# GpSimd waits for VectorE's normalisation in the last chunk of a Mamba and FFN kernel

## What was changed

In VectorE's table for the last chunk, norm 0 stands behind scan (4, 1) instead of scan (4, 2). In GpSimd's list of the last chunk, a wait follows std 0, for the four normalisations that VectorE does of it (`v_x1`); it stands ahead of the diagonal (diag 3) and of the drive for scans (5, 0) and (5, 1).

```diff
 DVE_LAST = {
     (2, 1): [("skip", 3)], (2, 2): [("clamp", 1)], (3, 1): [("r1", 0)], (3, 3): [("r1", 1)],
-    (4, 2): [("norm", 0)], (5, 3): [("gs", 0)], (6, 1): [("gs", 1)],
+    (4, 1): [("norm", 0)], (5, 3): [("gs", 0)], (6, 1): [("gs", 1)],
...
                 if what == "std" and (late if i else tail):
                     scale_and_shift(k + (-2 if i else -1), i)
+                if what == "std" and i == 0 and not head:
+                    eng.wait_ge(v_x1, (k + -1).count(4, 4))
                 if what == "first_diag":
```

## The computation

```python
# layer 1: selective scan
xz = einsum('bld,ed->ble', x, W_in);  xi, z = split(xz, 2)
u  = silu(causal_conv4(xi, conv_w) + conv_b)
dbl = einsum('blc,ec->ble', u, W_xproj)          # dt rank 16, B 16, C 16
dt = softplus(dbl[..., :16] @ W_dt.T + b_dt)
# for each token: h = h * exp(dt * A) + (dt * u) * B ;  y = sum over states of h * C
y  = (y + u * D_skip) * silu(z)
x1 = layernorm(x + y @ W_out.T)
# layer 2: gated FFN with integer weights / 127
h  = silu(x1 @ w_gate.T) * (x1 @ w_up.T)
out = layernorm(x1 + h @ w_down.T)
```

## The kernel as it stood

| what | before |
|---|---|
| median of three runs | 1813.12 us |
| the profiled execution's own time | 1811.88 us |
| its span in the profile | 1810.2 us |
| TensorE busy | 1738.4 us (96%) |
| VectorE busy | 1708.0 us (94%) |
| ScalarE busy | 1714.3 us (95%) |
| GpSimd busy | 1496.8 us (83%) |
| granted TensorE clock, mean | 0.992 |

### Its profile

One profiled execution on the slowest core, in us unless ns is written; L12 is line 12 of the kernel. 1 busy time (PEld: TensorE's weight loads), 2 busy tenths in 40 slices (PEclk: granted clock), 3 DMA queues, 4 the chain that ended last, 5 costly groups with the idle time before them and its releaser, 6 DMA issues.

```text
span 1810.2 us, 40427 instructions
## 1 busy us (share of the span) xinstructions
PE 1738.4 (96%) x15678; PEld 1214.1 (67%) x15678; DVE 1708.0 (94%) x2003; ACT 1714.3 (95%) x2907; POOL 1496.8 (83%) x852
## 2 busy tenths in 40 slices
PE   7779999999999999999999999999999999999897
PEld 3456676767667676676767667676676767667576
DVE  5989999999999999999999999999999999999974
ACT  6899999999999999999999999999999999999871
POOL 5887997979979797997979889797997979899750
PEclk9999999999999999999999999999999999999999
DMA  7040121304013040211304013030311304021000
GB/s 209 1 119 1 23 98 15 118 1 114 19 15 118 14 118 1 59 74 15 117 10 123 1 15 118 15 118 1 90 43 15 118 12 120 1 54 67 1 25 24
DMA packets 171487, 100.57 MB, mean 56 GB/s; under 512 B 139408, under 2 KB 157584, under 8 KB 163232
## 3 DMA queue, kind: packets, MB, share of 16 engines
q1 hardware_dynamic: 171296, 97.98, 18.9%
HBM read 88.52 MB, written 9.44 MB: 54 GB/s over the span
## 4 chain that ended last, share of the span: by engine, by line
PE 44%; ACT 28%; DVE 14%; issue 9%; POOL 4%; DMA 1%; SPq 0%; ACTq 0%; POOLq 0%; DVEq 0%
PE ring L1172 16%; PE tp L1151 13%; ACT decay L702 9%; ACT hT L709 8%; DVE h L913 7%; PE yb L1165 7%; PE ring L1264 4%; DVE acc L934 4%; POOL drive L568 3%; PE ring L1209 2%; ACT L739 2%; ACT acc L718 1%; ACT sz L739 1%; PE ring L1230 1%; ACT u L735 1%
## 5 line engine op out<-in xcount | busy, mean ns | idle before, releaser
L568 POOL TENSOR_TENSOR drive<-dtu,b_all 128x1024 f32<-128x1024 f32 x511 | 1217.1, 2417 | 9.7 <-DVE h L913 7.4
L702 ACT ACTIVATE decay<-dt,a_neg 128x512 f32<-128x512 f32 x1024 | 706.8, 718 | 9.5 <-DVE h L913 8.7
L1151 PEld LDWEIGHTS tp<-ident,h 128*128 128x128 f32 x4096 | 463.3, 141 | 251.4 <-issue 122.4
L913 DVE TENSOR_TENSOR_SCAN h<-decay,h,drive 128x512 f32<-128x512 f32 x512 | 620.8, 1268 | 8.7 <-ACT decay L702 4.5
L913 DVE TENSOR_TENSOR_SCAN h<-decay,drive 128x512 f32<-128x512 f32 x512 | 592.6, 1209 | 26.0 <-ACT decay L702 23.4
L709 ACT ACTIVATE hT<-tp 128x512 f32<-128x512 f32 x1024 | 596.8, 619 | 20.5 <-PE tp L1151 19.6
L1151 PE MATMUL tp<-ident,h 128*128 128x128 f32 x4096 | 564.2, 277 | 45.8 <-ACT hT L709 32.8
L1165 PE MATMUL yb<-hT,diag_c 128*32 128x128 f32 x8192 | 275.5, 277 | 6.5 <-ACT yt L730 5.3
L1165 PEld LDWEIGHTS yb<-hT,diag_c 128*32 128x32 f32 x8192 | 210.6, 110 | 82.0 <-issue 47.9
L1172 PE MATMUL ring<-xt,w_in 128*128 128x512 f32 x512 | 245.1, 602 | 2.4 <-ACT acc L750 2.4
L934 DVE SCALAR_TENSOR_TENSOR acc<-xi,cw,acc 128x512 f32<-128x512 f32 x189 | 160.0, 867 | 14.1 <-ACT xi L720 10.2
(11 more groups left out here) (134 smaller groups left out, 1669.0 us busy)
## 6 DMA issues: line engine op xcount, KB each, us to landing
b_all<-bc_scratch SPq DMA_DIRECT2D x63, 1024.0 KB, 6.9
xt<-in_xT SPq DMA_DIRECT2D x16, 512.0 KB, 4.4
res<-in_x SPq DMA_DIRECT2D x16, 512.0 KB, 5.8
out<-res SPq DMA_DIRECT2D x15, 512.0 KB, 2.9
c_col<-bc_scratch SPq DMA_DIRECT2D x256, 2.0 KB, 2.4
bc_scratch<-dbl SPq DMA_DIRECT2D x16, 64.0 KB, 1.6
b_all<-bc_scratch SPq DMA_DIRECT2D x2, 512.0 KB, 4.6
w_g<-in_w_gT SPq DMA_DIRECT2D x1, 768.0 KB, 7.0
```

What stands on the lines that cost most here:

```text
L568: tt(drive[:, j % 4, :, :], src, b_all[:, n:n + 2, :], ALU.mult).then_inc(g_dr, 1)
L702: act(decay[decay_slot(k.parity, i)][:, :], dt[:, cb, :], ACT.Exp, scale=a_neg[:, cb, n:n + 1]).then_inc(a_da, 1)
L913: nc.vector.tensor_tensor_scan(h[:, h_slot(k.parity, q), at:at + T, i % 4], decay[decay_slot(k.parity, i)][:, :], drive[:, (i // 2) % 4, i ...
L1151: last = nc.tensor.transpose(tp[g % 2][:, b * P:(b + 1) * P], h[:, h_slot(k.parity, q), t0:t0 + TS, :].rearrange("p t s -> p (t s)"), iden ...
```

## Measured

Change in run time: -0.49%.

| | before | after |
|---|---|---|
| median of five runs | 1812.05 us (1811.12 to 1816.79) | 1804.47 us (1801.32 to 1806.15) |
| the profiled execution's own time | 1811.88 us | 1806.15 us |
| its span | 1810.2 us | 1804.4 us |

The ratio is 0.9951, with an interval of 0.9934 to 0.9969: the kernel is faster by 0.31% to 0.66%. The medians of the five runs differ by 7.6 us, the two traces by 5.8 us in the span.

What follows compares the result with a forecast made beforehand. The prediction took the order of VectorE's list to pace this stretch of the last chunk. Idle time of 4.4 us and some 0.5 us of slow transposes go: 1813.1 - 4.7 = 1808.4 us, range 1806.2 to 1811.2.

Steps and rivals of the forecast that it cites:

- Normalisations held off by GpSimd: Last chunk, VectorE: four normalisations took 6.35 us under GpSimd's three drives; with GpSimd standing still they would take 1.6 us.
- TensorE's idle time of 4.4 us gone: Last chunk: TensorE, dry for 4.38 us until the quad's fourth scan, would hardly wait, so 4.4 us go.
- GpSimd's own 2 us of waiting costs nothing: Last chunk: GpSimd's diagonal starts 2.4 us later, next drive a us after scan 19; other engines' work covers that.
- The half clock worth 0.5 us: TensorE's next four transposes behind its pause took 1.07 us against 0.60 later; some 0.5 us would go.
- All that follows moves up by the same amount: TensorE leads to ScalarE copies and decays that VectorE awaits, so everything behind moves up by 4.4 to 4.9 us.
- The other side: Normalisations keep 6.35 us for another reason, GpSimd stands until 1682.6, kernel ends near 1814 us; no separate chance given.

## Review

### Why the prediction was right in its mechanism and short in its size

**The cause.** In the last chunk VectorE's four normalisations ran beside GpSimd's drives (products of 128x1024, 2.4 us each), and three of them were held off, each until the drive that ran had ended: 6.35 us for 1.36 us of work. TensorE, which needs the scans behind them, stood still for 4.38 us, and its clock fell to half behind that. Making GpSimd wait takes both away, and 5.96 us are gained by the next scan that waits for ScalarE. Shown by: with GpSimd's wait alone, and the normalisations at their old place, they took 1.36 us and the kernel came to a ratio of 0.9977; with the earlier place alone they stayed held, 7.65 us, and the kernel at 1.0006, not told apart from no change; cutting the drives in two cut the longest normalisation from 2.46 to 1.44 us at equal work of GpSimd.

**Normalisations held off by GpSimd: right.** Forecast 1.6 us once GpSimd waits, measured 1.36 us. One row was misread on the way: the normalisations did not lie wholly under the drives. Those ended near 1683.65 us, the normalisations at 1684.12, and the fourth ran behind the drives in its usual 0.40 us.

**TensorE's idle time of 4.4 us gone: right.** TensorE's transposes of the four scans' states start 4.45 us sooner, and its pause of 4.38 us is gone.

**GpSimd's own 2 us of waiting costs nothing: right.** It waited 2.03 us; its next drive came 0.76 us late for VectorE, covered by the work of TensorE and ScalarE. The forecast had it catch up in 9.12 us of idle time ahead of its product dtu, and there was hardly anything to catch up: a wait of 1.75 us for VectorE fell away, and its fifth drive ended 0.2 us later than before.

**The half clock worth 0.5 us: wrong, and the step that failed.** The sum held 0.5 us for transposes at the lower clock. I counted one group, the four transposes of the scans' states right behind the pause (1.07 us against 0.60), although the window's clock of 0.88 over 14 us covered more. The clock was at half for 3.5 us, and two further groups ran in it on the same path: the eight transposes of the normalised result took 1.92 us (1.04 after), the next eight of the scans' states 1.51 us (1.04 after). From the first transposes to the next waiting scan it took 4.87 us before and 3.36 after, which makes 1.51 us, three times my term. With only TensorE's pause filled by useless products the clock stayed at 1.00 and the same path took 3.31 us instead of 4.87, though the fill, at 7.13 us, was longer than the pause and the kernel as a whole slower (ratio 1.0012). The Trainium skill, page TensorE: Matmul & The Clock Gate, section What's actually happening, describes the clock gate with two states, 1.2 GHz idle and 2.4 GHz busy; by that a mean of 0.88 over 14 us is 3.4 us at the lower level (0.12 x 14 / 0.5), an estimate, and the window of 0.51 over 3.5 us agrees.

**All that follows moves up by the same amount: right up to the end of the scans, open behind it.** Gained by the next waiting scan: 5.96 us; by VectorE's first operation behind the last scan: 5.95 us, and 5.96 in a second trace of the changed kernel. At the end of the span the first trace has 6.07 us, the second 4.62, as one group of TensorE's products ran at the lower clock there (3.06 us instead of 1.89).

**The time.** Forecast 1808.4 us (1806.2 to 1811.2), measured 1804.47. Of the 3.9 us between them, 1.3 us are the clock term (6.0 instead of 4.7 us); it alone would have put the forecast at 1807.1, still within its range. Another 1.1 us are the base: the kernel before had a median of 1813.12 us in three runs and 1812.05 in five. The rest, some 1.6 us, is the spread of the medians: the first ones differ by 7.6 us, those of a second measurement on another chip by 4.6 us (ratio 0.9967, which is 6.0 us). So that the measured time fell below the range is the mis-sized term together with chance. Two places of that spread are seen in the two traces of the changed kernel: they reached the scan pair ahead of the normalisations at 1669.55 and at 1674.10 us, 4.5 us apart before the change acts, and differed by 1.45 us behind the scans. What makes either was not tried.

**The other side.** The rival, that the normalisations stay slow for another reason and the kernel ends near 1814 us, fell: once GpSimd waits, they take 1.36 us.

### What to carry to other kernels

Where a short VectorE operation takes a multiple of its median, lay GpSimd's rows beside it: if its parts end where GpSimd's operations end, moving it in its list does not help, and a short wait of GpSimd does, as long as what it hands on still comes in time (2.03 us of waiting brought 6.0 us up to the end of the scans; with the wait alone GpSimd stood 3.62 us, and 5.2 us were gained there). Look first whether other stages have that wait already: here the 14 earlier chunks had it by way of the convolution. Rewriting the operation in a form that reads two tensors from SBUF did not help; a form that goes free was not found here. Price a pause of TensorE by its length plus all matmul groups on the path behind it that ran at the lower clock, read from a fine window, not from one group.

### What the runs showed of the hardware

- A scalar_tensor_tensor of 128x256 with two SBUF inputs was held off by GpSimd as the tensor_scalar was: 6.82 against 6.35 us for four. It slowed the three drives beside it a little (7.36 us, against 7.10 beside the tensor_scalar).
- GpSimd, whose operation ran first, was hardly slowed: three drives took 7.10 us (2.37 each) beside held tensor_scalar operations, and five took 11.71 us (2.34 each) beside scans.
- One normalisation gets in at each boundary between GpSimd's operations, so the hold goes by their length: at most 2.46 us at 2.4 us each, at most 1.44 us at 1.3 us each. One that starts when no drive runs takes its 0.40 us.
- TensorE's granted clock was about half behind its pauses: 0.51 over 3.5 us behind 4.38 us, 0.52 over 3.5 us behind 3.31 us (with the drives cut in two). In the longest one, 5.26 us with the earlier place alone, it fell within the pause already (0.70 from 1682.0 to 1686.9). With 7.13 us of useless products in the place of the pause it stayed at 1.00.
